# Attention and expert block on one core: squares taken on ScalarE, added constants folded away, one DMA for the maxima, and a new order of all steps

### What is the reference?

```python
# block 1, per batch: 16 query heads, 4 key heads, head size 8
q, k, v = x @ w_q, x @ w_k, x @ w_v
q, k = rope(rms_norm(q)), rope(rms_norm(k))
scores = tanh(q @ k.T / sqrt(8) / 50) * 50        # causal
x = layernorm(x + softmax(scores) @ v @ w_o)
# block 2: 16 heads of 8, no mask, then a routed feed-forward
hn = layernorm(x) * ln1_g + ln1_b
x2 = x + attention(hn) @ wo + bo
h2 = layernorm(x2) * ln2_g + ln2_b
e = argmax(h2 @ gate_w + gate_b)                   # one expert of 8 for a token
x = layernorm(x + x2 + relu(h2 @ w1[e] + b1[e]) @ w2[e] + b2[e])
```

### What does the change do?

1. Squares: ACT squares q and k straight out of PSUM, before the rotation and already divided by 8 (new step `a_sq`), into a tile with nine columns per head. The ninth holds the constant 1e-5. DVE sums nine columns (`a_red`). `a_sum` shrinks to the addition of the two halves (`a_add`). `a_rope` now waits for `a_sq`.
2. The two additions behind the moments of block 1 become one on POOL (`c_pow`), for which the gain of the first layernorm of block 2 is multiplied by (1+1e-5)^-0.5 once; the addition behind the moments in `f_mo` moves to POOL too (`f_pow`).
3. `d_m` issues one DMA instead of four.
4. `ORDER` is another table: all steps have new ranks, and `w_fill` has 335 steps instead of 731.
5. `g_row` waits for the scatters of two fixed batches of its plan, instead of the last two that stand ahead of it in the list.

```diff
 ORDER = {
-    "w_fill": (20, 40, 60, 80, 100, 120, 220, 240, 280, 300, 320, 340, 360, 380, 520, 540, 560, 580, 600, 620, 720,
+    "w_fill": (1, 2, 3, 4, 5, 6, 7, 8, 9, 10, 11, 12, 13, 14, 15, 16, 17, 18, 19, 20, 21, 22, 25, 26, 27, 28, 29, 30,
...
             def d_m(n):
                 sp.wait_ge(n_s.sem, n_s.upto(n, "mT"))
-                for i in range(4):
-                    sp.dma_start(qs2[32 * i + 24:32 * i + 25, n % 2, :, :], mT2[4 * i:4 * i + 4, n % 2, :]
-                                 ).then_inc(m_in[n % 2], 16)
+                sp.dma_start(qs2[24:P:32, n % 2, :, :], mT2[:, n % 2, :]
+                             ).then_inc(m_in[n % 2], 16)
...
-                for n in scattered[s][-2:]:
+                for n in (PLANS[k][0] - 1, PLANS[k][0]):
...
+            def a_sq(n):
+                act.wait_ge(a_t.sem, a_t.upto(n, "qkv"))
+                wait(act, a_m, n - 1, "sum")
+                nc.scalar.activation(sq1[:, :, :, 0:HD], bank("a_qkv", n)[:].rearrange("p (t h e) -> p t h e", t=T, e=HD)[:, :, 0:HT, :],
+                                     ACT.Square, scale=float(HD) ** -0.5).then_inc(a_q.sem, 1)
...
             def a_rope(n):
-                dve.wait_ge(a_t.sem, a_t.upto(n, "qkv"))
+                dve.wait_ge(a_q.sem, a_q.upto(n, "sq"))
...
-            def a_sum(n):
+            def a_add(n):
                 dve.wait_ge(a_v.sem, a_v.upto(n, "in"))
                 nc.vector.tensor_tensor(rot1[:], rot1[:], sw1[:], ALU.add).then_inc(a_v.sem, 1)
-                dve.wait_ge(a_v.sem, a_v.upto(n, "rot"))
-                nc.vector.tensor_tensor(sw1[:], rot1[:], rot1[:], ALU.mult).then_inc(a_v.sem, 1)
-                dve.wait_ge(a_v.sem, a_v.upto(n, "sq"))
-                nc.vector.tensor_reduce(ss1[:], sw1[:].rearrange("p t (h e) -> p (t h) e", e=HD), X, ALU.add
-                                        ).then_inc(a_v.sem, 1)
-                dve.wait_ge(a_v.sem, a_v.upto(n, "sum"))
+
+            def a_red(n):
+                dve.wait_ge(a_q.sem, a_q.upto(n, "sq"))
                 wait(dve, a_p, n - 1, "rms")
-                nc.vector.tensor_scalar(ms1[:], ss1[:], 1.0 / HD, EPS, ALU.mult, ALU.add).then_inc(a_v.sem, 1)
+                nc.vector.tensor_reduce(ss1[:], sq1[:].rearrange("p t h e -> p (t h) e"), X, ALU.add
+                                        ).then_inc(a_m.sem, 1)
...
             def c_mo(n):
                 dve.wait_ge(c_v.sem, c_v.upto(n, "res"))
                 moments(r1[:, n % 2], st1, mv1[:, n % 2], n, c_v)
-                dve.wait_ge(c_v.sem, c_v.upto(n, "mv"))
-                nc.vector.tensor_scalar(ve1[:, 0, :], mv1[:, n % 2, :, 1], EPS, None, ALU.add).then_inc(c_v.sem, 1)
-                nc.vector.tensor_scalar(ve1[:, 1, :], mv1[:, n % 2, :, 1], 1.0 + EPS, EPS * EPS, ALU.mult, ALU.add
-                                        ).then_inc(c_v.sem, 1)
...
             def c_pow(n):
-                pool.wait_ge(c_v.sem, c_v.upto(n, "ve1"))
+                pool.wait_ge(c_v.sem, c_v.upto(n, "mv"))
+                nc.gpsimd.tensor_tensor(ve1[:], mv1[:, n % 2, :, 1].rearrange("p (a t) -> p a t", a=1).broadcast_to([P, 2, T]),
+                                        const["more"].rearrange("p (k t) -> p k t", t=T), ALU.add).then_inc(c_p.sem, 1)
+                pool.wait_ge(c_p.sem, c_p.upto(n, "more"))
...
             def f_pow(n):
-                pool.wait_ge(f_v.sem, f_v.upto(n, "ve"))
+                pool.wait_ge(f_v.sem, f_v.upto(n, "mv"))
+                nc.gpsimd.tensor_scalar(ve3[:], mv3[:, :, 1], EPS, None, ALU.add).then_inc(f_p.sem, 1)
+                pool.wait_ge(f_p.sem, f_p.upto(n, "ve"))
```

More of the change, by code:

```diff
@@ L38 @@
 NCONST = dict(revexp=2 * E, base=E, ids=4, part=1, steps=E * (TOK // P), ends=E * (TOK // P), upto=E * E, slot=SLOTS * E,
-              slotrow=SLOTS, half=HA)
+              slotrow=SLOTS, half=HA, more=2 * T)
 def constants():
@@ L66, in constants @@
         half=rows(np.full(HA, -0.5)),
+        more=rows([EPS] * T + [EPS * EPS / (1.0 + EPS)] * T),
     )
@@ L176 @@
-    "a_rope": (420, 680, 2100, 4260, 7120, 10840, 14120, 17260, 19920, 23380, 26520, 29900, 33780, 37220, 40360, 42720),
-    "a_sum": (440, 700, 2620, 4620, 7440, 10980, 14140, 17400, 20480, 23500, 27060, 30300, 33980, 37240, 40560, 42760),
-    "a_root": (460, 1020),
-    "a_split": (500, 1060, 3400, 6280, 8160, 12080, 15100, 18080, 21480, 25040, 27860, 31700, 35560, 38240, 41600,
-        44280),
-    "a_stack": (660, 1260, 3940, 6460, 8180, 12340, 15180, 18420, 21600, 25600, 28280, 32320, 35980, 38480, 41700,
-        44420),
@@ new lines @@
+    "a_root": (42, 133),
+    "a_rope": (38, 85, 199, 294, 421, 548, 698, 826, 954, 1090, 1234, 1373, 1532, 1649, 1805, 1939),
+    "a_split": (82, 147, 227, 336, 449, 606, 733, 860, 1007, 1154, 1271, 1452, 1633, 1695, 1882, 1998),
+    "a_sq": (34, 81, 187, 287, 406, 535, 688, 821, 941, 1082, 1227, 1369, 1519, 1643, 1798, 1925),
+    "a_stack": (84, 156, 267, 342, 467, 626, 739, 873, 1016, 1168, 1306, 1461, 1642, 1718, 1892, 2009),
+    "a_xT": (23, 75, 146, 275, 322, 454, 613, 806, 910, 1063, 1150, 1248, 1418, 1585, 1689, 1908),
@@ new lines @@
+    "g_out": (1885, 1909, 2052, 2061, 2139, 2261, 2282, 2269, 2289, 2362, 2370, 2453, 2495, 2517, 2486, 2546, 2575,
+        2567, 2580, 2593, 2607, 2631, 2622, 2642, 2652, 2660, 2672, 2683, 2694, 2705, 2716, 2727, 2738, 2746, 2757,
+        2764, 2771, 2776, 2778),
+    "g_row": (1566, 1554, 1559, 1652, 1616, 1601, 1625, 1607, 2083, 2242, 2192, 2150, 2161, 2156, 2397, 2426, 2228,
+        2493, 2501, 2520, 2545, 2537, 2512, 2576, 2592, 2585, 2606, 2600, 2624, 2633, 2640, 2658, 2663, 2676, 2693,
+        2704, 2715, 2726, 2737),
@@ new lines @@
+    "g_z": (1687, 1711, 1822, 1899, 2017, 2056, 2093, 2097, 2214, 2320, 2351, 2380, 2392, 2436, 2446, 2491, 2506,
+        2533, 2569, 2574, 2582, 2599, 2610, 2621, 2630, 2641, 2655, 2664, 2675, 2686, 2697, 2708, 2719, 2730, 2742,
+        2749, 2760, 2766, 2772),
+    "p_bT": (319,),
+    "p_bTc": (332,),
+    "p_parts": (157,),
+    "p_plan": (1517, 2126, 2477, 2561),
+    "q_pad0": (2379,),
+    "q_pad1": (2384,),
+    "q_pad2": (2390,),
+    "q_pad3": (2401,),
+    "q_pad4": (2405,),
+    "q_pad5": (2410,),
@@ L630, in post_ln_block @@
         rows_out = [sem(f"rows_out{j}") for j in range(2)]
-        s_v = steps("s_v", "identh base tail ids pad padcol fr frend given")
+        s_v = steps("s_v", "identh base tail ids pad padcol fr frend given eps")
         s_p = steps("s_p", "blank v1 v2 k2 v1a v1b v2a v2b ms")
@@ L638, in post_ln_block @@
         root_v = steps("root_v", "shift guess yy0 ym0 y0 yy1 ym1 y1 yy2 ym2")
-        a_v = steps("a_v", "in rot sq sum ms qn hi lo")
+        a_v = steps("a_v", "in rot qn hi lo")
+        a_q = steps("a_q", "sq")
+        a_m = steps("a_m", "sum")
         a_wq = steps("a_wq", "qT")
@@ L648, in post_ln_block @@
         c_s = steps("c_s", "sum oT")
-        c_v = steps("c_v", "rec o res st mv ve0 ve1 xh")
-        c_p = steps("c_p", "rstd x1 x1b")
+        c_v = steps("c_v", "rec o res st mv xh")
+        c_p = steps("c_p", "more rstd x1 x1b")
+        gain_s = steps("gain_s", "gain")
         MAXES = " ".join(f"max{j}" for j in range(8))
@@ L657, in post_ln_block @@
         d_v = steps("d_v", "qkv0 qkv1 hi lo")
+        d_p = steps("d_p", "stack")
         d_wq = steps("d_wq", "qT")
         d_wk = steps("d_wk", "kT")
-        d_p = steps("d_p", "stack")
         m_t = steps("m_t", MAXES)
@@ L666, in post_ln_block @@
         f_s = steps("f_s", "sum oT hT")
-        f_v = steps("f_v", "rec o x2 st mv ve xh lg top eq rev top2 hot rb0 rb1 place posf pos")
-        f_p = steps("f_p", "rstd sum id")
+        f_v = steps("f_v", "rec o x2 st mv xh lg top eq rev top2 hot rb0 rb1 place posf pos")
+        f_p = steps("f_p", "ve rstd sum id")
         parts_v = steps("parts_v", "clear top rest middle1 middle2 less low pick")
@@ L1146, in d_xTc @@
                     act.wait_ge(weights_in, WEIGHTS_IN)
+                    nc.scalar.activation(gain2[:], ln_cols[:, 0:1], ACT.Identity, scale=(1.0 + EPS) ** -0.5
+                                         ).then_inc(gain_s.sem, 1)
+                    act.wait_ge(gain_s.sem, gain_s.upto(0, "gain"))
                 act.wait_ge(d_t.sem, d_t.upto(n, "xT"))
-                nc.scalar.activation(hnT[:], bank("d_xT", n)[:, 0:S], ACT.Identity, scale=ln_cols[:, 0:1],
+                nc.scalar.activation(hnT[:], bank("d_xT", n)[:, 0:S], ACT.Identity, scale=gain2[:],
                                      bias=ln_cols[:, 1:2]).then_inc(d_s.sem, 1)
@@ L1557, in g_y @@
                                         ALU.subtract, ALU.mult).then_inc(y_v.sem, 1)
-            parts = dict(a_rope=a_rope, a_sum=a_sum, a_root=a_root, a_split=a_split, a_qTc=a_qTc, a_kTc=a_kTc, c_o=c_o, c_r=c_r,
+            parts = dict(a_rope=a_rope, a_add=a_add, a_red=a_red, a_root=a_root, a_split=a_split, a_qTc=a_qTc, a_kTc=a_kTc, c_o=c_o, c_r=c_r,
```

(12 more changed lines are left out.)

392 lines of the change are left out of this document (97 added, 295 removed), and 125 rows, old and new, of the table ORDER.

### Where does the old version spend its time?

One profiled execution on the slowest core, in us unless ns is written; L12 is line 12 of the kernel. 1 busy time (PEld: TensorE's weight loads), 2 busy tenths in 40 slices (PEclk: granted clock), 3 DMA queues, 4 the chain that ended last, 5 costly groups with the idle time before them and its releaser, 6 DMA issues.

```text
span 634.2 us, 17034 instructions
## 1 busy us (share of the span) xinstructions
PE 566.4 (89%) x6112; PEld 352.5 (56%) x6112; DVE 490.1 (77%) x1360; ACT 422.3 (67%) x645; POOL 417.1 (66%) x441
## 2 busy tenths in 40 slices
PE   2697789999998999999999999999999999989891
PEld 2364344555454645555555665656656566578791
DVE  1735997798987897889889989999997978455542
ACT  1384717878796687587789598969777582645560
POOL 3357947576869678577786878879766062546664
PEclk9688899999998998999999999999999999899996
DMA  5500001000000000000103130000113219245640
GB/s 142 160 2 18 1 31 41 10 2 10 25 22 18 10 10 19 21 9 10 37 10 95 51 102 23 11 2 7 54 47 113 80 54 331 72 128 153 180 148 11
DMA packets 31731, 35.98 MB, mean 57 GB/s; under 512 B 6890, under 2 KB 23696, under 8 KB 31648
## 3 DMA queue, kind: packets, MB, share of 16 engines
q1 hardware_dynamic: 27712, 27.16, 14.8%
q0 software_dynamic: 2784, 6.43, 2.8%
q10 hardware_dynamic: 1152, 1.30, 0.7%
HBM read 21.97 MB, written 13.23 MB: 56 GB/s over the span
## 4 chain that ended last, share of the span: by engine, by line
PE 56%; DVE 18%; issue 7%; POOL 6%; ACT 6%; SPq 3%; DMA 3%; ACTq 0%; POOLq 0%; DVEq 0%
PE out L1033 8%; DVE mx L1386 7%; PE ring_p L857 7%; PE ring_s L1019 5%; PE ring_p L1099 5%; PE ring_s L999 4%; PE out L918 3%; PE ring_p L1087 3%; PE ring_s L905 2%; SPq L788 2%; PE ring_p L970 2%; PE ring_p L977 2%; DMA qs<-mT 2%; PE ring_s L1087 2%; PE out L931 2%
## 5 line engine op out<-in xcount | busy, mean ns | idle before, releaser
L1386 DVE TENSOR_REDUCE mx<-ring_s 128x4 f32<-128x1024 f32 x128 | 152.1, 1219 | 11.5 <-PE ring_s L999 9.9
L1160 ACT ACTIVATE p<-ring_s 128x1024 f32<-128x1024 f32 x128 | 125.2, 1028 | 28.2 <-PE ring_s L1019 27.6
L857 PE MATMUL ring_p<-blank 128*128 128x256 f16 x633 | 110.9, 284 | 14.9 <-DMA w_qkv<-in_L_attn_w_v 9.5
L1129 ACT ACTIVATE p<-ring_s 128x1024 f32<-128x1024 f32 x96 | 96.7, 1023 | 35.2 <-PE ring_s L905 33.6
L1590 POOL TENSOR_SCALAR stack<-stack 128x256 f16<-128x256 f16 (+1 forms) x96 | 65.6, 706 | 64.7 <-DVE stack L1378 33.2
L1587 POOL TENSOR_TENSOR rs<-ms,small 128x40 f32<-128x40 f32 x14 | 96.0, 6860 | 14.8 <-DVE ms L1249 14.4
L1606 POOL TENSOR_SCALAR_AFFINE_SELECT p<-p 128x512 f32<-128x512 f32 (+1 forms) x96 | 76.4, 805 | 36.8 <-ACT p L1133 36.1
L1133 ACT ACTIVATE p<-p 128x1024 f32<-128x1024 f32 x96 | 99.1, 1059 | 0.5
L857 PEld LDWEIGHTS ring_p<-blank 128*128 128x128 f16 x633 | 57.8, 102 | 49.5 <-issue 23.7
L1033 PE MATMUL out<-p,v 128*32 128x256 f32 x1024 | 69.1, 398 | 0.0
L999 PE MATMUL ring_s<-kc,qs 32*128 32x256 f16 x512 | 50.1, 278 | 9.0 <-DVE qs L1300 3.4
(11 more groups left out here) (169 smaller groups left out, 1084.3 us busy)
## 6 DMA issues: line engine op xcount, KB each, us to landing
w_up<-in_L_ffn_w SPq DMA_DIRECT2D x39, 256.0 KB, 2.7
routed_rows<-padrow SPq DMA_DIRECT2D x8, 660.0 KB, 7.4
t_row<-routed_rows SPq DMA_DIRECT2D x39, 132.0 KB, 2.2
xs<-in_L_attn_x SPq DMA_DIRECT2D x16, 128.0 KB, 2.2
qs<-mT SPq DMA_DIRECT2D x64, 2.0 KB
routed_rows<-padrow SPq DMA_DIRECT2D x7, 132.0 KB, 1.9
out<-t_y,t_idx POOLq DMA_INDIRECT x39, 2.8
b_down<-in_L_ffn_b SPq DMA_DIRECT2D x1, 512.0 KB, 5.1
```

The lines of the kernel that those rows point to most:

```text
L857: nc.tensor.matmul(spare[:, 0:256], blank[:, 0:P], blank[:, 0:256], start=True, stop=True)
L1129: nc.scalar.activation(p1[:, u], bank(f"b_sc{u}", n)[:], ACT.Tanh, scale=float(ISQ / CAP)).then_inc(b_s.sem, 1)
L1160: nc.scalar.activation(p2[:, u], bank(f"e_sc{u}", n)[:], ACT.Exp, scale=float(ISQ)).then_inc(e_s.sem, 1)
L1386: nc.vector.tensor_reduce(mx2[:, t, 2 * pair:2 * pair + 2, 2 * k:2 * k + 2], bank(f"d_mx{j}", n)[:].rearrange("p (z g s) -> p z g s", z=2, ...
```

### What were the times without the change?

| | us |
|---|---|
| runs of the kernel before | 636.28 (median of 3), 631.78 to 637.45 |
| span of the profiled execution, first to last instruction | 634.2 |
| median of the runs less that span | 2.1 |
| PE busy (matmuls) | 566.4 (89%) |
| DVE busy | 490.1 (77%) |
| ACT busy | 422.3 (67%) |
| POOL busy | 417.1 (66%) |

### Did it help?

The changed kernel took 601.7 us (median of 4 runs, 599.7 to 612.1), against 636.8 for the kernel before beside it. The profiled execution has a span of 597.9 us.

The account below looks back on a forecast made before the run. The prediction held DVE tightest in the middle with PE close behind, PE at the end, a latency chain at the start. Terms -13.8 - 4.0 + 0 + 2.5 + 0 + 0 = -15.3 took 636.3 to 621 us, range 603 to 642.

Parts of the forecast that it names:

- the last of the sum: All steps standing in another order, over the whole kernel: put at 0, with +-10 us in the range.
- DVE work, -13.8: DVE loses 18.1 us of work in all; 13.8 us of it counts, in batches where DVE is dense.
- The bias preparation, -4.0: p_parts, 6.5 us of DVE work, moves into DVE's idle time in batch 1: -4.0, bounds -6.5 and 0.
- The one DMA, 0: Three fewer issues for the maxima: gain in the last batch and waits in the middle cancel; bounds -13.3 and +16.
- the two entries of -2.0 and +2.0: For the maxima's DMA: -2.0 us for the last batch, +2.0 us for waits in the middle.
- The 7.9 us in 16 waits: The prediction's reading of how long PE waited for the maxima's DMAs in the kernel before.
- At the start +2.5: More fillers ahead of batch 0's first transpose delay it, less what the clock gives back: +2.5, bounds -3 and +6.
- Elsewhere 0: Fewer fillers after the start: gain from freed matmuls against loss of clock, taken as 0, bounds -23 and +35.
- rival A: Fillers were in the way: -23, 598 us, chance 0.12; sign: middle PE busy time falls by more than the fillers' own.
- C's sign: Granted clock under 0.95 from 95 to 395 us, marking the slower-clock rival: 653 us, chance 0.17.
- ACT and POOL, 0: Added squares on ACT (at most 9.4 us) and additions on POOL (7 to 33 us) hide in idle time: 0.
- The last stage: The end, from 554 us, with expert slots alone: same work, so a change over 3 us means something was missed.

Follow-up runs that it names:

- order_alone: The kernel before's old instructions put in the new order, with its 335 filler steps and g_row's fixed batches: 673.1 us, 1.061.
- before_onedma: The kernel before with one DMA for the maxima instead of four, nothing else changed: 631.3 us, 0.995.
- after_latered: The changed kernel with a_add and a_red moved to right behind a_rope, ACT still squaring: 619.9 us, 0.975.
- after_morefill: The changed kernel with 370 more filler steps, two ahead of every user of ring_p in the middle: 624.4 us, 0.987.
- edits_earlyred: All new instructions in the kernel before's order, with a_red ahead of a_rope instead of behind it: 644.6 us, 1.012.
- before_thin: The kernel before with every fourth of its middle fillers kept, 335 filler steps in all instead of 731: 652.4 us, 1.025.
- squares_alone: The kernel before with only the squares moved to ACT and the nine-column sum, in the old order with four DMAs: 643.5 us, 1.013.
- after_fewstart: The changed kernel with the 26 fillers of before at the start instead of 105: 602.8 us, 0.947.
- after_nofill: The changed kernel without its 125 fillers in the middle; the other 210 stay: 609.4 us, 0.955.

### Why was the prediction wrong?

**The step that failed** is the last of the sum: "All steps being in another order has no row of its own. I give it 0, and +-10 in the range." With the new instructions the order is worth 44.5 us. It was put at 0 only because no row showed it, but the new order and the new instructions work together: apart, neither gains. Undone one by one in the new order, the four DMAs, the squares on DVE and the additions on DVE cost 48 or more, 30 and 2 us, and `order_alone`, which undoes all three, stands 71 us above the changed kernel. That the trace of before has no row for it was true, but two things could have been read from it and from the new order together. `a_sum` was split, and the half that reads the squares had been put ahead of the rotation in 11 batches; the trace before has POOL waiting 14.4 us in 8 for `a_sum`'s result, and a power of 6.8 us behind it. And the order decides how much of every latency is covered, so a price taken from the old order (`before_onedma`: 3 us) says nothing of the new one (29).

**Where the 44.5 us are.** The early sum accounts for 18 of them at most (`after_latered`), fewer fillers for up to 23 (`after_morefill`), the early `p_parts` for up to 8. Each is what the new kernel loses when one part is undone; they overlap, and they hang on the order, as the same parts put into the old order give 2 to 4 (`edits_earlyred`), -16 (`before_thin`) and were not tried for `p_parts`. How much lies in the closer packing of all the other steps was not isolated, nor was `g_row`'s wait for fixed batches, given 0, which was changed in both halves.

**DVE work, -13.8.** The direction was right for the new order. DVE's work fell by 24 us. In the new order squares on DVE cost some 12 us in place of 8 of work, and the additions 2; together these are near the term, which is partly luck, since it was worked out on the order before. There the same shift of work cost 8 (`squares_alone`), where a new wait of DVE for the squares showed (11.1 us in 9).

**The bias preparation, -4.0.** Undone, it costs 8 to 11. The sign was right, the size at or beyond its bound of 6.5; the late block also goes with a clock of 0.95 instead of 1.00 from 95 to 270 us, so not all of it is DVE's time.

**The one DMA, 0.** Within the new kernel PE's waits stayed as they were (5.1 us against 5.6), as the two entries of -2.0 and +2.0 said. The 7.9 us in 16 waits of the prediction were misread: they add PE's and PEld's rows of the same waits, which were 5.6 us in 11 batches. But the term hid what the short latency made possible: with four DMAs the new order loses 29 us with the 370 fillers and 48 or more without. The count of matmuls between `d_mT` and `e_sc0` (12 instead of 25) was the sign of it, and I used it only for a cost of 1.2 us a batch.

**Fillers.** At the start +2.5 was forecast. The delay came (the first transpose at 13.87 us instead of 10.79), but nothing of it was left at the end (`after_fewstart`). Elsewhere 0, with bounds of -23 and +35: putting fillers back costs 23, so in the new order this term was the rival A's, and A's 598 us is near what was measured. A's mechanism does not hold in the order before, where fewer fillers lose 16 us, and its sign did not show either: over the whole run PE's busy time fell by 41 us, less than that of the fillers (76 us, both filler lines together). C's sign, a clock under 0.95 from 95 to 395 us, does show in `before_thin` (0.93) and in `order_alone` (0.87, in the longest of its runs). The Trainium skill's remark on transposes ("TensorE: Matmul & The Clock Gate", "Part 4: PE-mode transpose"), that they don't count as busy in the same way, was read as a threat to the kernel with the fewer fillers. Its clock from 95 to 270 us was 1.00, so the trace does not bear that reading out for the new order. With no fillers there at all (`after_nofill`) it was 0.91. No run here sets transposes apart from other matmuls.

**ACT and POOL, 0.** "Below nothing it can't go, because it is added work" was wrong for ACT's square: where the sum of the squares stands ahead of the rotation, it lets the power, with 6.8 us the longest operation behind it, start early. The sizes were right: 434 ns for the square, against 589 as the bound, and 206 ns (median) for the addition on four columns, against 0.22 to 1.04 us.

**The last stage** was to stay as it was within 3 us. From ACT's copy for the gate of batch 15 to the end of the span it went from 70.0 us to 65.3. That is 4.7, so something was missed there. The premise that its work is the same was wrong: behind that copy the trace before has 35 filler matmuls (5.9 us of PE) and the matmuls of 22 slots' second layer (25.0 us), the changed kernel 12 fillers (2.0 us) and 21 slots (24.0 us). No run tests whether that is the whole difference. Nor are only slots left from 554 us, as the prediction has it: that copy, for the gate of batch 15, is at 564.2.

### What carries over to other kernels?

In this kernel an order written by hand fitted the latencies of the instructions that it was made for: the new instructions in the old order (+12 us) and the old ones in the new (+39) both lost where together they gained 35. So make the order anew with them and judge the pair as one. In such a diff look first for a result that has become free of a step it used to wait for, and for the longest operation behind it; here its early start was worth some 18 us, the work saved some 12. The number of fillers belongs to the density of the order: count what they cost on the chain and what the clock does without them, in the order that they will stand in.
